# The middle pairs of heads in a fused decoder layer: a loop over two at a time, or six written out

## The diff under test

In `for_pairs` the inner hardware loop becomes a Python loop, so the six middle pairs stand one after the other in the programs of the three engines; the buffers still alternate. The loop over batches stays a hardware loop.

```diff
                 j = b * NP
                 prologue(b, j)
                 attention(j, 0, True, False)
-                with eng.Fori(0, (NP - 2) // 2) as two:
-                    attention(j + two * 2 + 1, 1, False, False)
-                    attention(j + two * 2 + 2, 0, False, False)
+                for pair in range(1, NP - 1):
+                    attention(j + pair, pair % 2, False, False)
                 attention(j + (NP - 1), 1, False, True)
                 drain(j + (NP - 1))
```

## The computation

```python
q, k, v = proj(Wq), proj(Wk), proj(Wv)          # (B, 16, 1024, 64)
q = q * cos + rotate_half(q) * sin
k = k * cos + rotate_half(k) * sin
scores = einsum('bhqd,bhkd->bhqk', q, k) / sqrt(64)
scores = where(causal, -inf, scores)
attn = softmax(scores, axis=-1)
out = einsum('bhqk,bhkd->bhqd', attn, v)
x = x + out.transpose(0, 2, 1, 3).reshape(B, S, H) @ Wo.T
```

## Baseline

| | |
|---|---|
| time, median of 3 runs | 7976.89 us (7974.31 to 7977.77) |
| profiled execution: time, span | 7973.0 us, 7971.4 us |
| TensorE matmul (PE) busy | 7279.0 us, 91% |
| VectorE (DVE) busy | 4039.8 us, 51% |
| ScalarE (ACT) busy | 3494.3 us, 44% |
| PE busy in 169 to 232 us, two loop pairs in progress | 60.79 of 63 us |
| granted TensorE clock, whole span | 0.962 |

### Its profile

How to read it: one execution, slowest core, us unless ns; L and a number is a source line. 1 busy time by engine, 2 the same in 40 slices (tenths; PEclk the granted TensorE clock), 3 DMA queues, 4 the chain that set the end, 5 groups by cost and what they waited for, 6 DMA issues and landing times.

```text
span 7971.4 us, 127669 instructions
## 1 busy us (share of the span) xinstructions
PE 7279.0 (91%) x39854; PEld 6170.5 (77%) x39856; DVE 4039.8 (51%) x8063; ACT 3494.3 (44%) x6664; POOL 1726.8 (22%) x1646
## 2 busy tenths in 40 slices
PE   8998997997996988994899999999999999999999
PEld 7887886886885777773777888877887878887887
DVE  6666666666665444345444444444444444444444
ACT  5665665665665122110344444444444444444443
POOL 1111111111110000000233333333333333333333
PEclk9998998998998999996899999999999999999999
DMA  1101111111102111211455555555555555555555
GB/s 58 32 25 51 27 31 43 32 32 43 32 25 81 64 67 64 93 56 39 134 163 153 155 154 154 155 158 157 155 153 172 150 163 155 155 153 157 154 155 145
DMA packets 286465, 826.59 MB, mean 104 GB/s; under 512 B 35872, under 2 KB 103456, under 8 KB 286112
## 3 DMA queue, kind: packets, MB, share of 16 engines
q0 software_dynamic: 98928, 365.58, 18.9%
q1 hardware_dynamic: 187184, 456.61, 17.5%
HBM read 615.37 MB, written 206.70 MB: 103 GB/s over the span
## 4 chain that ended last, share of the span: by engine, by line
PE 44%; DMA 2%; issue 2%; DVE 1%; DVEq 1%; ACT 1%; POOLq 0%; ACTq 0%; POOL 0%
PE ps_gu L1612 9%; PE ps_gu L1614 9%; PE ps_gu L1613 9%; PE ps_y L1612 4%; PE ps_y L1614 4%; PE ps_y L1613 4%; PE ps_xe L1632 3%; DMA xt_rows<-rows,gather_t 2%; PE ps_xe L1641 1%; DVEq L1482 1%; PE ps_l L1621 1%; DVE gu_lo L1972 1%; POOLq L1482 0%; ACT y_last L1774 0%; ACT xs_hi L1757 0%
## 5 line engine op out<-in xcount | busy, mean ns | idle before, releaser
L1612 PE MATMUL ps_gu<-xs_hi,gu_hi 128*128 128x512 f32 x3072 | 1232.2, 401 | 95.0 <-DVE gu_lo L1972 95.0
L1614 PE MATMUL ps_gu<-xs_hi,gu_lo 128*128 128x512 f32 x3072 | 1213.0, 395 | 0.0
L1613 PE MATMUL ps_gu<-xs_lo,gu_hi 128*128 128x512 f32 x3072 | 1209.8, 394 | 0.0
L1612 PEld LDWEIGHTS ps_gu<-xs_hi,gu_hi 128*128 128x128 f32 x3072 | 583.0, 190 | 240.9 <-DVE gu_lo L1972 122.5
L347 PE MATMUL ps_qkv<-w_hi,xt_hi 128*128 128x384 f32 x1920 | 711.3, 370 | 51.9 <-DVE v L637 51.9
L1591 POOL TENSOR_TENSOR dn_lo<-raw_w,dn_hi 128x512 fp32r<-128x512 f32 x384 | 485.2, 1298 | 1007.8 <-ACT dn_hi L1793 1007.8
L1614 PEld LDWEIGHTS ps_gu<-xs_hi,gu_lo 128*128 128x128 f32 x3072 | 582.9, 190 | 131.1
L1613 PEld LDWEIGHTS ps_gu<-xs_lo,gu_hi 128*128 128x128 f32 x3072 | 583.2, 190 | 122.3
L707 DVE TENSOR_TENSOR pt_lo<-ps_t,pt_hi 128x512 fp32r<-128x512 f32 (+3 forms) x768 | 425.3, 554 | 451.7 <-ACT pt_hi L556 438.8
L347 PE MATMUL ps_qkv<-w_hi,xt_lo 128*128 128x384 f32 x1920 | 653.3, 340 | 0.0
L347 PE MATMUL ps_qkv<-w_lo,xt_hi 128*128 128x384 f32 x1920 | 651.5, 339 | 0.0
(11 more groups left out here) (303 smaller groups left out, 16328.8 us busy)
## 6 DMA issues: line engine op xcount, KB each, us to landing
raw_w<-w_gu SPq DMA_DIRECT2D x384, 512.0 KB, 4.1
raw_w<-w_down SPq DMA_DIRECT2D x192, 512.0 KB, 6.7
w_raw<-wqkv SPq DMA_DIRECT2D x260, 192.0 KB, 2.5
out<-residual SPq DMA_DIRECT2D x36, 512.0 KB, 2.6
probs<-x SPq DMA_DIRECT2D x32, 512.0 KB, 3.4
attn_out<-out_t POOLq DMA_DIRECT2D x128, 128.0 KB, 2.2
residual<-x SPq DMA_DIRECT2D x32, 512.0 KB, 4.2
stage<-attn_out SPq DMA_DIRECT2D x32, 512.0 KB, 5.1
```

The costliest lines, as they stand in the source:

```text
L1612: pe.matmul(out, a_hi, w_hi, start=first, stop=False)
L1613: pe.matmul(out, a_hi, w_lo, start=False, stop=False)
L1614: return pe.matmul(out, a_lo, w_hi, start=False, stop=last)
```

## On the chip

New time over old: 0.9964, so close to no change.

The kernel with the six pairs written out takes 7947.14 us (median of 7 runs, 7943.47 to 7952.97), against 7976.89 us before (7 runs, 7973.31 to 7986.96). The ratio is 0.9964, with a 95% interval of 0.9953 to 0.9975: 29.75 us, or 0.37%, faster. The profiled execution took 7952.35 us, its span is 7950.7 us. The instructions on VectorE (8063) and ScalarE (6664) are as many as before, TensorE's matmuls too but for one record; they are busy for 7270.9 us, 8 us less.

The account below looks back on a forecast made before the run. TensorE was taken to set the pace in self-attention, so only its losses at seams count. Eight jumps at about 3.5 us make 28 us; allowing for some return, 7976.9 - 26 = 7951 us, in 8 of 10 cases 7940 to 7967 us.

Parts of the forecast that it names:

- What bounds the kernel there: Middle pairs of self-attention: TensorE streams almost without a gap, so only what it loses at a seam and doesn't win back matters.
- The main cause: Seams between middle pairs: the inner loop's eight jumps back cost about 3.5 us each, 28 us in all; the change removes them.
- TensorE's pause of 0.94 us: At one followed seam, TensorE's transposes wait 0.94 us at the jump for nothing the profile shows; eight such waits total 9.4 us.
- its wait of 2.16 us for VectorE: At the same seam, TensorE waits another 2.16 us until the output tile is added up, because VectorE resumes late.
- the pace: VectorE's time from one pair's last step to the next's: 73.2 us with a jump, 69.6 us without; about 3.5 us per jump.
- The size of a jump: At the seams between middle pairs: about 3.5 us per jump from VectorE's pace, 28 us for eight.
- The allowance: A little of the 28 us was allowed to return as ordinary waits, so 26 us was taken as the gain.
- The other side: Longer straight instructions arrive late: 5 us in each of 24 middle pairs would give 8071 us; little weight, slower 0.06.

## Review

### Why the prediction was right, and where its sum was luck

The forecast was 7951 us, from 28 us for eight jumps less 2 us that might return; measured were 7947.14 us, 29.75 us less, and 28.8 us less in the attention stage. The gain came from removing the eight jumps back over two pairs of heads: each had made the interval from one pair to the next 4.1 us longer, 73.7 instead of 69.6 us. Point by point:

- *What bounds the kernel there.* It was said that TensorE sets the pace and that only what it loses at the seams counts. It held: pairs without a jump take 69.6 us in both kernels, TensorE is busy for 66.6 us of them, and the intervals with a jump fell from 73.7 us on average to 69.6.
- *The main cause.* It was said that jumping back costs the time, and that the seam inside the old loop body shows what is left without a jump. It held. Eight taken jumps over three instructions put back on every engine left the time at 7944.26 us; three loops of one pass, with counters and tests but no jump back, took 7942.11 us. What held the engines at a long jump was not shown. What was measured beside it is the traffic on the instruction queues: in the whole execution 353 packets with the long jumps and 301 without, as many with the short jumps as with none, and each engine that kept its long jumps added packets of its own (16 for TensorE, 20 for VectorE, 17 for ScalarE over eight jumps). That the engines waited for these packets is the author's guess; no run held the packets back by themselves.
- *The step that missed: TensorE's pause of 0.94 us and its wait of 2.16 us for VectorE, added up as the cost of a jump.* The forecast followed one seam, got 3.1 us and took the pace, 3.5 us per jump, as confirming it. That the two came so close was luck. A seam without a jump has a wait of 1.1 us of its own, which that seam lacked, so TensorE's idle time in that interval was only 1.95 us longer; the other 1.7 us were slower matmuls, with a granted clock of 0.50 for 3.4 us, which the forecast did not look at. As causes the pauses don't add up either. With TensorE alone written out, which by the sum would bring 8 x 0.94 = 7.5 us, the kernel took 7973.45 us against 7972.0 us before, ratio 1.000 (0.9991 to 1.001). With ScalarE and VectorE written out it took 7958.84 us, ratio 0.9983. Per jump, the loop on TensorE alone cost 1.0 us (where the clock did not fall), on ScalarE alone, whose pauses the forecast left out, 1.8 us, on VectorE alone 3.1 us; that makes 5.9 us, and all three together cost 4.1 us. VectorE's late return is the longest of three pauses that run side by side, and it hides most of the others.
- *The size of a jump.* The pace gave 3.5 us from one seam. The mean of eight is 4.1 us: three of the eight had 6.8 us at half clock, not 3.4 us, and cost 5.2 us, while the other five cost 3.5 us.
- *The allowance.* Of 8 x 4.1 = 33 us the stage gained 28.8 us, so about 4 us were lost again, twice what was allowed. They lie mainly in the first and last intervals of each batch and between batches; which waits hold them was not followed. A jump taken too small and a return taken too small offset each other, so the sum looks better than its parts.
- *The other side.* A longer straight stretch of instructions that arrives late did not happen: no issue wait of TensorE's matmuls, VectorE or ScalarE is left among the middle pairs, and the stage's only ones are the three of the jump over batches, 17.6 us.

### What to carry to other kernels

In a loop on several engines, look for waits put down to issue whose number is that of the jumps back; their cost is read from the interval of the pacing engine's work with a jump against one without, over several jumps, not from one gap. Write the loop out on all engines that take part: here TensorE alone gave nothing clear of the noise and the two others 13 us, all three 30 us. A jump back over three instructions cost nothing that shows here (7944.26 us with eight of them, 7947.14 without) and one over two pairs cost 4.1 us, so in this kernel it was the far jump that was to be avoided, not the loop; distances in between were not tried.

### What was not expected of the hardware

- At every one of the eight old jumps the granted clock fell to 0.50 for 3.4 or 6.8 us, although TensorE's own pause had been 1.2 us on average and its wait for the output tile about 2 us more; around the first jump it was busy for 4.44 of 6.60 us.
- The first 3.4 us at half clock cost nothing where TensorE would have waited for VectorE anyway: with ScalarE and VectorE looping, the two intervals with such a stretch took 72.8 and 72.9 us and the five without one 72.5 to 73.1 us. Where only TensorE looped, the same stretch cost 1.6 to 1.9 us (72.20 and 72.52 against 70.6 us).
- VectorE, with 8063 instructions in the record against TensorE's 39854 matmuls, pauses longest at a jump: 26.8 us over eight, 3.35 us each, against 1.2 us on TensorE with all three looping and 1.8 us with TensorE looping alone.
